# Mask copies in place of mask matmuls, rotated score banks, three gate/up banks and a new start in a one-core transformer tower

### Which function is being tuned?

```python
h = layer_norm(emb_word[ids] + emb_pos, s, b)
for l in range(4):
    q, k, v = heads(h @ Wq + bq), heads(h @ Wk + bk), heads(h @ Wv + bv)
    a = band_attention(q, k, v, mask)          # softmax over keys with |i-j| <= 64
    h = layer_norm(h + a @ Wo + bo, ln1_s, ln1_b)
    f = gelu(h @ W1 + b1)
    h = layer_norm(h + f @ W2 + b2, ln2_s, ln2_b)
x = h + causal_attention(layer_norm(h))        # rotary q, k; softmax over k <= q
# router: each of 16 experts takes its 1024 best tokens, gated MLP of 192 -> 768 -> 192,
# silu(x Wg) * (x Wu) @ Wd, weighted by the token's sigmoid score, added to x + shared expert
```

### Which lines change?

It does six things at once. (1) Token layers: for heads 7, 8, 9 and 11 of the second score pass the mask is copied into PSUM by ScalarE, between exponentials, and the mask matmul is left out. (2) The first pass uses the banks in the order 2, 3, 0, 1, so the waits for the other turn's readers move from heads 0 and 1 to heads 2 and 3; the second pass rotates over banks 0, 1, 3 in place of 0, 1, in both kinds of layer; the hidden transposes go to bank 2. (3) The copy of the transposed norm `act_h1` moves from the end of a half to the next half, after the second exponential. (4) In the causal layer `dve_stack` is done in two parts, after the first and after the second row maximum. (5) Gate and up pieces of the experts are reordered: gate starts in the upper rows and up in the lower, with three banks each (two of the transposes' banks are added). (6) At the start ids and masks come in as plain rows and are turned by TensorE, the constants are loaded later, some loads change their place, and the stores of embedded rows come after the transposes in a half.

```diff
+WRITTEN = {6: (7, 8, 9), 10: (11,)}
+WRITTEN_HEADS = (7, 8, 9, 11)
@@ pe_hidden_T
-            ph.inc(pe_transposes((h1 if causal else hcur)[s], bank[s][0]), "hT_ps", s)
+            ph.inc(pe_transposes((h1 if causal else hcur)[s], bank[s][2]), "hT_ps", s)
@@ pe_scores1
-            if h == 0 and K:
+            if h == 2 and K:
                 ph.wait(pe, "y" if causal else "r2", K.s, K.it, 0)
-            if h == 1:
+            if h == 3:
                 ph.wait(pe, "h1T", s, F.it, 0)
...
-            dst = bank[s][h % 4]
+            dst = bank[s][(h + 2) % 4]
+        def keys_bank(ph, s, h):
+            return bank[s][(0, 1, 3)[h % 3]]
@@ pe_scores2
+            written = ph is tok and h in WRITTEN_HEADS
+            if h == 2 and ph is not tok:
+                ph.wait(pe, "sT", s, K.it, 0)
...
-            if h >= 2:
-                ph.wait(pe, "p", s, K.it, h - 1)
-            dst = bank[s][h % 2]
-            pe_mask(ph, dst, mseq[s] if ph is tok else maskb[:, 3, :])
+            dst = keys_bank(ph, s, h)
+            if written:
+                ph.wait(pe, "wm", s, K.it, WRITTEN_HEADS.index(h) + 1)
+            elif h >= 3:
+                ph.wait(pe, "p", s, K.it, h - 2)
+            if not written:
+                pe_mask(ph, dst, mseq[s] if ph is tok else maskb[:, 3, :])
@@ act_probabilities
             for h in range(NH):
+                if h == 2 and B:
+                    act_h1(ph, act, B)
                 ph.wait(act, "sc2", s, K.it, h + 1)
...
+                for later in WRITTEN.get(h, ()) if ph is tok else ():
+                    ph.wait(act, "p", s, K.it, later - 2)
+                    ph.inc(nc.scalar.copy(keys_bank(ph, s, later)[:, 0:SCOLS], mseq[s][:]), "wm", s)
@@ scalar_token, scalar_causal: at the end of the half
-            if K:
-                act_h1(ph, act, K)
@@ vector_causal
-                    if p == 0 and V:
-                        dve_stack(ph, dve, V, slice(NT, NT + T))
+                    if p < 2 and V:
+                        dve_stack(ph, dve, V, slice(NT, NT + T), (p,))
@@ start: ids and masks
-                sp.dma_start(ids_raw[:], a["x"].rearrange("b (t p) -> p (b t)", p=P), allow_slow_non_contiguous=True).then_inc(ids_in, 16)
+                sp.dma_start(ids_raw[:], a["x"]).then_inc(ids_in, 16)
+                sp.dma_start(eye[:], a["c_eye"]).then_inc(eye_in, 16)
...
-                        sp.dma_start(amc[:].rearrange("p (b t) -> p b t", t=T)[:, :, t], am_d[0:B, c:c + P].rearrange("b p -> p b"),
-                                     allow_slow_non_contiguous=True).then_inc(c_in, 16)
@@ sync half
                     if V:
                         transposes(V, K)
+                    if X:
+                        store_rows(X)
                     if G:
                         load_hidden(G, embedded)
...
-                    if X:
-                        store_rows(X)
@@ start: TensorE
-                pe.wait_ge(c_ok, 9)
+                for t in range(T):
+                    last = nc.tensor.transpose(ids_cols[:, t, :], idf[:, t * P:(t + 1) * P], eye[0:B, 0:B])
...
+                pe.wait_ge(c_ok, 7)
@@ experts
+        gate_bank, up_bank = [ps_x[0]] + ps_g, [ps_x[1]] + ps_u
...
-                for k in range(NF + 1):
-                    if k < NF:
-                        piece(2 * k, 0, True, True, False)
-                    if k > 0:
-                        piece(2 * k - 1, 0, False, False, False)
-                    if k < NF:
-                        piece(2 * k, 1, True, False, False)
-                    if k > 0:
-                        piece(2 * k - 1, 1, False, False, True)
-                    if k < NF:
-                        piece(2 * k + 1, 0, True, True, False)
-                        piece(2 * k, 0, False, False, True)
+                def begin(k):
+                    pe.wait_ge(sg_ok, e * NF + max(k - 1, 1))
+                    piece(wg, gate_bank, k, 0, top, True, False)
+                    pe.wait_ge(hid_ok, e * NF + max(k - 1, 1))
+                    piece(wu, up_bank, k, 0, low, True, False)
+                def middle(k):
+                    piece(wg, gate_bank, k, 1, top, False, False).then_inc(top_ps, 1)
+                    piece(wu, up_bank, k, 1, low, False, False).then_inc(low_ps, 1)
+                def end(k):
+                    pe.wait_ge(low_ps, e * NF + (k + 1))
+                    piece(wu, up_bank, k, 0, top, False, True).then_inc(u_ps, 1)
+                    pe.wait_ge(top_ps, e * NF + (k + 1))
+                    piece(wg, gate_bank, k, 0, low, False, True).then_inc(g_ps, 1)
+                for k in range(NF):
+                    begin(k)
                     if k > 0:
-                        piece(2 * k - 1, 0, False, False, False)
+                        end(k - 1)
+                    middle(k)
+                end(NF - 1)
```

More of the change, by code:

```diff
@@ L282, in tower @@
         zero = sb("zero", [P, 1], F32)
-        ids_raw = sb("ids_raw", [P, NT], I32)
-        idf = sb("idf", [P, NT], F32)
-        neg = sb("neg", [P, NT], F32)
+        ids_raw = sb("ids_raw", [B, S], I32)
+        idf = sb("idf", [B, S], F32)
+        neg = sb("neg", [B, S], F32)
+        keepf = sb("keepf", [B, S], F32)
         ids = sb("ids", [P, NT + T], I32)
@@ L307, in tower @@
                                                          sem("first"))
+        eye_in, ids_ps, cols_ps = sem("eye_in"), sem("ids_ps"), sem("cols_ps")
+        by_column = lambda x: x.rearrange("p (b t) -> p t b", t=T)
+        ids_cols, keep_cols, am_cols = (x.rearrange("p (t b) -> p t b", t=T) for x in (
+            bank[1][3][:, 0:NT], bank[1][2][:, 0:NT], bank[1][2][:, NT:2 * NT]))
         first_in, gathered, z_ok, z_out, now_ok = [[sem(f"{key}{s}") for s in ST] for key in (
@@ L419, in pe_products @@
                 ph.wait(pe, "v", s, K.it)
-            if g == 2 and ph is not tok:
-                ph.wait(pe, "sT", s, K.it, 0)
             ph.wait(pe, "p", s, K.it, 4 * g + 4)
@@ L640, in act_probabilities @@
                     ph.wait(act, "pv", s, K.it, h - NPT + 1)
-                ph.inc(nc.scalar.activation(pT[s][:, h % NPT, :], bank[s][h % 2][:, 0:SCOLS], ACT.Exp, scale=SCALE), "p", s)
+                ph.inc(nc.scalar.activation(pT[s][:, h % NPT, :], keys_bank(ph, s, h)[:, 0:SCOLS], ACT.Exp, scale=SCALE), "p", s)
+                for later in WRITTEN.get(h, ()) if ph is tok else ():
+                    ph.wait(act, "p", s, K.it, later - 2)
+                    ph.inc(nc.scalar.copy(keys_bank(ph, s, later)[:, 0:SCOLS], mseq[s][:]), "wm", s)
             ph.wait(act, "pv", s, K.it, 8)
@@ L648, in act_hidden @@
             ph.wait(act, "hT_ps", G.s, G.it)
-            ph.inc(nc.scalar.copy(hTa[G.s][0:DC], bank[G.s][0][0:DC, :]), "hT", G.s)
+            ph.inc(nc.scalar.copy(hTa[G.s][0:DC], bank[G.s][2][0:DC, :]), "hT", G.s)
         def act_att(ph, act, K):
@@ L675, in scalar_token @@
             if K:
-                act_probabilities(ph, act, K)
+                act_probabilities(ph, act, K, B)
+            elif B:
+                act_h1(ph, act, B)
             if G:
@@ L838, in dve_split, with dve_stack @@
             ch.end()
-        def dve_stack(ph, dve, F, cols):
+        def dve_stack(ph, dve, F, cols, parts=(0, 1)):
             s = F.s
             side = lambda w: stack[s][:, :, w].rearrange("p t h (m d) -> p t h m d", d=DH)
-            ph.wait(dve, "sl", s, F.it)
-            nc.vector.tensor_tensor(side(0)[:, :, :, 5], rem[s][:, :, 0], side(0)[:, :, :, 1], ALU.subtract)
-            nc.vector.tensor_tensor(side(1)[:, :, :, 4], rem[s][:, :, 1], side(1)[:, :, :, 1], ALU.subtract)
+            if 0 in parts:
+                ph.wait(dve, "sl", s, F.it)
+                nc.vector.tensor_tensor(side(0)[:, :, :, 5], rem[s][:, :, 0], side(0)[:, :, :, 1], ALU.subtract)
+                nc.vector.tensor_tensor(side(1)[:, :, :, 4], rem[s][:, :, 1], side(1)[:, :, :, 1], ALU.subtract)
+            if 1 not in parts:
+                return
             for w, dst, src in ((0, 2, 0), (0, 4, 0), (0, 3, 1), (1, 3, 0), (1, 5, 0), (1, 2, 1)):
@@ L1259, in first_dve, with keys_dve, masks_dve @@
             dve.wait_ge(row_in, 32)
-        def setup_dve(dve):
-            dve.wait_ge(c_in, 16 * 7)
+        def keys_dve(dve):
+            dve.wait_ge(cols_ps, 1)
+            nc.vector.memset(live[:, NT:], 1.0)
+            nc.vector.tensor_scalar(by_column(live[:, 0:NT]), am_cols, -1.0, 1.0, ALU.mult, ALU.add)
+            nc.vector.tensor_copy(by_column(amp[:]), am_cols)
+            nc.vector.memset(kb[:, NT:], 0.0).then_inc(c_ok, 1)
+            nc.vector.tensor_scalar(by_column(kb[:, 0:NT]), keep_cols, -NEG_KEY, NEG_KEY, ALU.mult, ALU.add).then_inc(c_ok, 1)
+        def masks_dve(dve):
+            dve.wait_ge(eye_in, 16)
             nc.vector.tensor_copy(eyeb[:], eye[:]).then_inc(c_ok, 1)
+            dve.wait_ge(c_in, 16 * 3)
+            dve.wait_ge(c_ok, 7)
```

(71 more changed lines are left out.)

70 lines of the change are left out of this document (34 added, 36 removed).

### Where does the old version spend its time?

How to read it: one execution, slowest core, us unless ns; L and a number is a source line. 1 busy time by engine, 2 the same in 40 slices (tenths; PEclk the granted TensorE clock), 3 DMA queues, 4 the chain that set the end, 5 groups by cost and what they waited for, 6 DMA issues and landing times. The chain is left out here.

```text
span 5386.9 us, 119439 instructions
## 1 busy us (share of the span) xinstructions
PE 5019.4 (93%) x41842; PEld 3994.9 (74%) x41842; DVE 3503.2 (65%) x8996; ACT 2570.7 (48%) x5128; POOL 1158.5 (22%) x1094
## 2 busy tenths in 40 slices
PE   3999999999999999999999999879999953999999
PEld 2888888788888788888788888657777742777777
DVE  5788876666766666676666666477777745434432
ACT  1555555555555555555555555445555530111111
POOL 2222221111111111111111111100000001545453
PEclk8999999999999999999999999989999986999999
DMA  6555544444444444444444444244444420333332
GB/s 111 103 109 110 110 105 98 104 92 91 91 92 100 101 97 95 95 92 91 110 91 91 92 96 96 72 86 98 98 96 94 96 74 17 66 86 81 72 89 42
DMA packets 1283818, 488.72 MB, mean 91 GB/s; under 512 B 1086931, under 2 KB 1270352, under 8 KB 1283696
## 3 DMA queue, kind: packets, MB, share of 16 engines
q1 hardware_dynamic: 1255952, 450.23, 38.2%
q0 software_dynamic: 27744, 36.92, 4.2%
HBM read 162.63 MB, written 60.28 MB: 41 GB/s over the span
## 5 line engine op out<-in xcount | busy, mean ns | idle before, releaser
L641 ACT ACTIVATE pT<-banks 128x384 f32<-128x384 f32 x1920 | 923.5, 490 | 781.2 <-PE banks L410 769.7
L859 DVE TENSOR_REDUCE mx<-banks 128x4 f32<-128x768 f32 x768 | 718.9, 949 | 292.9 <-PE banks L391 292.8
L373 PE MATMUL banks<-maskb,eyeb 128*128 128x384 bf16 (+1 forms) x2304 | 720.6, 313 | 96.3 <-DMA qkT<-stack 30.4
L1086 POOL TENSOR_TENSOR rstd<-ve,half 128x2 f32<-128x2 f32 x288 | 211.8, 735 | 2762.7 <-DVE ve L768 2762.7
L391 PE MATMUL banks<-qkT 128*128 128x192 bf16 (+2 forms) x3840 | 635.1, 248 | 0.0
L410 PE MATMUL banks<-qkT 128*128 128x192 bf16 (+2 forms) x3840 | 633.2, 247 | 0.0
L509 PE MATMUL banks<-w,pT 128*128 128x192 f32 x3072 | 554.5, 330 | 0.0
L509 PEld LDWEIGHTS banks<-w,pT 128*128 128x128 f32 x3072 | 492.7, 190 | 42.5 <-issue 21.9
L373 PE MATMUL banks<-mseq,eyeb 128*128 128x384 bf16 x1536 | 504.5, 328 | 14.2 <-DMA qkT<-mrT 9.0
L1958 PE MATMUL ps_g<-exp_xT,exp_wg 64*128 64x512 f32 x1152 | 474.1, 592 | 1.0 <-ACT exp_xT L1731 1.0
L495 PE MATMUL banks<-nT,w 128*128 128x256 f32 x1920 | 471.2, 381 | 3.6 <-ACT nT L657 1.3
(11 more groups left out here) (209 smaller groups left out, 8762.5 us busy)
## 6 DMA issues: line engine op xcount, KB each, us to landing
hcur<-hbuf SPq DMA_DIRECT2D x162, 192.0 KB, 2.6
resid<-hbuf SPq DMA_DIRECT2D x160, 192.0 KB, 2.5
amb<-am_d SPq DMA_DIRECT2D x130, 192.0 KB, 3.1
hbuf<-hout SPq DMA_DIRECT2D x128, 192.0 KB, 2.0
exp_wg<-in_ewg SPq DMA_DIRECT2D x16, 768.0 KB
exp_wu<-in_ewu SPq DMA_DIRECT2D x16, 768.0 KB
exp_wd<-in_ewd SPq DMA_DIRECT2D x16, 576.0 KB
xs<-xr SPq DMA_DIRECT2D x32, 272.0 KB, 2.2
```

Source lines behind the costliest of these rows:

```text
L373: nc.tensor.matmul(part(dst), eyeb[:], part(mask), start=True, stop=ph is not tok)
L641: ph.inc(nc.scalar.activation(pT[s][:, h % NPT, :], bank[s][h % 2][:, 0:SCOLS], ACT.Exp, scale=SCALE), "p", s)
L859: last = nc.vector.tensor_reduce(mx[s][:, :, at].rearrange("p t h -> p h t"), src[:, :, 0:SCOLS].rearrange("p h (t k) -> p h t k", t=T), A ...
```

### What were the times without the change?

| quantity | value |
|---|---|
| measured median | 5412.76 us |
| profiled execution, own time | 5388.73 us |
| its span | 5386.9 us |
| TensorE busy | 5019.4 us (93%), 41842 matmuls |
| VectorE busy | 3503.2 us (65%) |
| ScalarE busy | 2570.7 us (48%) |
| GpSimd busy | 1158.5 us (22%) |
| TensorE busy in 2000 to 3000 us (token layers) | 992.1 us |
| TensorE busy in 3900 to 4100 us (causal layer) | 187.8 us |
| TensorE busy in 4700 to 5387 us (experts) | 672.6 us |
| TensorE busy in 0 to 60 us (start) | 4.5 us |

### What did the forecast say?

TensorE was taken to bound the kernel almost throughout. Token halves 90, causal halves 35, experts 27 and start 20 us sum to 172 us, so 5240 us, 5185 to 5325 us in 8 of 10 cases.

### Did it help?

The kernel now needs 3.1% less time.

The changed kernel takes 5245.94 us, median of four runs (5242.43 to 5248.62), against 5414.45 us (5410.46 to 5417.18) of the kernel before: ratio 0.9689, interval 0.9672 to 0.9706. That is 168.5 us faster.

The account below looks back on a forecast made before the run.

Parts of the forecast that it names:

- The token layers, forecast at 90 us: 128 token halves: fewer mask matmuls and an earlier first pass, less some given back, net 0.7 us each, 90 us in all.
- four mask matmuls of 0.16 us: Token halves: four mask matmuls fewer, each holding TensorE for 0.16 us, give 0.64 us a half.
- the gap at the start of the first pass: Token halves: the first pass begins without VectorE's read of the feed-forward sum, which leaves a gap of about 0.3 us.
- 0.25 us given back: Token halves: the copy for head 11 and row maxima VectorE can only just keep up with cost 0.25 us.
- The rival: Token halves: late copies make TensorE wait out each of four, 2.6 us a half; about 5580 us, slower 0.05.
- The causal layer, forecast at 35 us: 32 causal halves: third bank and stack in two parts remove waits of 0.57 and most of 0.80 us; 1.1 us each.
- The start, forecast at 20 us: Kernel start: keys transposed in the kernel come early, ending TensorE's wait until 54.79 us; about 20 us of gain.
- The experts, forecast at 27 us: 16 experts, gate/up stages: the new order pairs all pieces, 1.7 us an expert, 27 us.
- its one term: Gate/up stage: unpaired pieces at its start and end get partners, halving these stretches, 1.7 us an expert.

Follow-up runs that it names:

- a second comparison: The changed kernel run again with no edit, beside the kernel before: 5243.80 us against 5415.67 us, ratio 0.968.

### Why was the prediction right, and where one of its steps was not?

Forecast were 5240 us and a gain of 172 us; measured were 5245.94 us, 168.5 us less than before, and 171.9 us less in a second comparison. The gain has no single cause. It is the sum of several shortenings of what TensorE does or waits for, found by putting one part back at a time: the mask copies are worth 42.0 us, the order of the experts' pieces 40.7 us, the rotated banks with the moved norm copy about 39 us, the new start 23.4 us. Together these are 145 us; the other 27 us are left to the third bank of the second pass and the stack in two parts, which were not tried alone, and to what the parts do for each other.

**The token layers, forecast at 90 us: right in mechanism, somewhat too large.** The forecast was 0.64 us a half for four mask matmuls of 0.16 us and 0.3 us for the gap at the start of the first pass, less 0.25 us given back, 0.7 us for each of 128 halves. The trace has 26.28 us a half before and 25.64 us after, 0.64 us, and the token layers are 78.7 us shorter. The copies alone gave 0.31 us a half, so their give-back was about 0.33 us: VectorE's row maximum now ends one wait in every half (39 waits, 10.6 us in a stretch of 1000 us), and the fourth mask matmul, gone from the stretch between the last two bursts of products, shortens it by nothing (2.21 us with the mask matmuls put back, 2.27 us with the copies). The rotated banks brought the first mask matmul of the first pass from 0.91 or 0.99 us, by turns from half to half, to 0.66 us after the start of the half. With the banks put back the half was 0.29 us longer, close to the 0.3 us read from the gap.

The rival, copies that come too late and stall TensorE at each copied head, did not happen: three copies take 1.30 us in one burst and TensorE goes on in steps of 0.17 us behind them. ScalarE had the time. Its idle time ahead of the exponentials fell from 781.2 us to 511.5 us, and is not used up. The Trainium skill, "PSUM — Partial Sum Buffer", section "The four PSUM rules", tells why a copy can take the place of a matmul at all: writes of ScalarE leave the bits alone that say whether a matmul adds or overwrites, so a matmul without the starting flag adds to what the copy left wherever an earlier matmul has set the bit. No run here shows the bits themselves; what the runs show is the price, 0.43 us of ScalarE for 0.16 us of TensorE.

**The causal layer, forecast at 35 us: right.** Expected were the end of a 0.57 us wait for the exponential (third bank) and of most of a 0.80 us wait for the row maximum (stack in two parts), 1.1 us for each of 32 halves. The half fell from 26.44 to 25.26 us, 1.18 us, and the layer by 35.3 us. The wait for the exponential is gone, and of the row maximum one of 0.47 us is left elsewhere. But about 0.35 us of the 1.18 us belong to the order of banks: with it put back the causal half was 25.61 us. The forecast had not given it a share here, so it took too much for the bank and the stack.

**The start, forecast at 20 us: right.** The first scores came 36 us earlier, but the first store of a layer's output 27 us earlier; 9 us of the head start were lost on the way. With the old start put back the kernel took 23.4 us more.

**The experts, forecast at 27 us: this step failed, though its one term was right.** The forecast took 1.7 us an expert from two stretches in which gate or up pieces ran without a partner in the other rows of the array. That came as forecast: in the last expert, beside which nothing is gathered, the gate/up stage takes 32.61 us from the start of its first piece to that of its last in the old order and 30.95 us in the new, 1.66 us less, in every trace of either order. What failed is that nothing was set against it. Behind the stage, from the last piece to the down stage, the time grew from 3.51 to 3.91 us, and by 0.6 us in the last two experts; half of the 0.4 us is a longer wait for a transpose's reader (0.37 instead of 0.17 us). That leaves 1.1 to 1.3 us an expert, about 20 us for 16.

The forecast also had no term for the gathers. Measured from first to last piece, the stages beside gathers take 31.3 to 32.7 us in the changed kernel (means 32.16 and 31.85 us in its two traces), not 30.95: releases between TensorE's pieces come late there. The one trace of the kernel before has no such loss, 32.62 us in each stage. So whole stretches of the experts compared, 826.4 us before, 825.0 and 820.8 us after, differ by 1 to 6 us only.

Yet with the old order put back the kernel took 40.7 us more. In this run's trace the old order loses as well, and more: 34.66 us in the mean beside gathers, with releases over 1 us late near the seventh of the eight gathers, and 860.0 us for the whole stretch. With the same order and without those gathers, for 14 experts, every stage from the second on took 32.61 us again, and the kernel 5248.59 us, 35.9 us less. So it is the gathers that the late releases come from. Of the 35 to 39 us by which the experts' stretch is longer with the old order put back, about 20 us are the pairing less what is lost behind the stages. Another 12 to 16 us are smaller losses beside the gathers in the new order, 1.21 and 0.90 us a stage against 2.05 us, for 14 stages. Some 3 us are left, and the clock has a part in them: in the first stage TensorE was granted the lower clock for 6.8 us in the old order and for 3.4 us in the new. Whether the third bank or the new sequence of the pieces makes the loss beside gathers smaller was not tried.

The Trainium skill, "TensorEngine Tiling (Array Packing)", section "Key Properties", says that different tiles may load weights and multiply in parallel, and the trace agrees: a gate piece in the upper rows and an up piece in the lower start within 0.01 us of each other, one pair every 0.43 us. Its section "Gotcha 1: PSUM Pressure" says that different row tiles cannot use one PSUM bank at the same time and that software has to see to that. The pieces' semaphores are there for that. In the stretch of the old order where TensorE was held up, the release that came 1.30 us after the piece before it was one of TensorE's own; for the next one, 1.45 us later, the trace shows no sender.

**What stays open.** The one trace of the kernel before shows none of the late releases, although it gathers the same rows. That execution took 5388.73 us, 22 us under the fastest of the eighteen timed ones (5410.46 us), which would fit if the timed executions had them; no trace of such an execution was taken, so this is argued and not shown. With it, how much of the 168.5 us belongs to the experts stays open: the traces give 1 to 6 us, the old order put back gives 40.7 us. What in a gather delays a release, its issue on GpSimd or its transfer, is not shown either. The token and causal shares of the bank order are from traces: 29 to 34 us over the token halves and 10 us over the causal ones, against 39 us in time.

The closeness of the total is in part luck. The token layers were 11 us short of their 90 us, the start gave 23 us (27 us in the traces) for 20, and the experts' 27 us left out both what is lost behind their stages, which makes the gain smaller, and the late releases, which make it larger wherever the old order has them.

### What carries over to other kernels?

When one engine's queue is the bound, count what leaves it, and then ask which engine ends the next wait: four matmuls of 0.16 us were worth 0.31 us, not 0.64, and with them gone VectorE's row maximum ends one more wait in every half. Compare the profiled execution's own time with the median before costing a stage from it, since a trace 24 us under the median may lack a delay that other executions have. Cost a new order of dependent pieces once where nothing runs beside it and once beside what usually does: here the pairing gave its 1.66 us in the last expert, and elsewhere late releases took 0.9 to 1.2 us of each stage in the new order and 2.05 us in the old.

### What did the runs show of the hardware?

- Beside GpSimd's gathers, releases that TensorE waits for between its matmuls can come late: up to 1.6 us in a wait, near the seventh of eight gathers, some 2.0 us an expert stage in the old order (mean 35.2 us against 33.13 us without gathers) and 0.9 to 1.2 us in the new. One of the traces has the gathers and no late release.
- Two 64-row matmuls of 512 columns in different rows of the array start together, and a pair takes 0.43 us whether its two starts fall within 0.01 us (new order) or 0.11 us apart (old order). At the end of a stage, where a piece has to wait for the other rows' piece on the same bank and nothing lies between, the step is 0.69 us (4801.22 to 4801.91 us in the first trace of the changed kernel).
- A ScalarE copy of 384 columns from a bf16 tile to PSUM takes 0.43 us in a burst of three (1.30 us), and 0.49 us alone.
